# Graph network kernel: first edges of destinations by search, ScalarE carries columns in the initial pass, early loads and combination around the turnovers

## The diff under test

1. Counting stage. The histogram of the destinations is gone for sorted destinations. In its place every 32nd destination is counted (49 columns of samples), which gives for each node the line of 32 edges in which its first edge lies; 49 indirect gathers fetch these lines, and a comparison with a sum gives the exact position. This work stands between blocks 5 and 8 of the 12 blocks of the source histogram. Only unsorted destinations still run the whole histogram, in a branch (`count_by_dst`). The 49 scatters of source rows move from the end of the counting stage to the start of the placing stage.
2. Initial pass. VectorE's five small copies of a tile (into and out of the carry tiles `qc` and `vc`, and `logm` into `v`) go; ScalarE writes column 0 of a tile from the last column of the tile before, and the `logm` column.
3. Passes and turnovers. The first two tiles' rows of the next pass are loaded at the start of the turnover; waits for the last scatters move from the turnover's end into the next pass; the first half of the cross-partition combination runs at the end of an attention pass beside its last stores; within a tile of an attention pass, the scan of the queries stands ahead of the step that waits for the gathers.

```diff
             GB_T = 16
+            SG = 32
+            NS = T // SG
+            BUILD, SEARCH = 5, 8
...
-                    pool.wait_ge(firsts, 1)
+                    pool.wait_ge(line_ok, 1)
+                    nc.gpsimd.sem_inc(go, 1)
+                    for j in range(NB):
+                        nc.gpsimd.indirect_dma_start(out=lines[:, j, :], out_offset=None, in_=dst_lines,
+                                                     in_offset=bass.IndirectOffsetOnAxis(ap=line_i[:, j:j + 1], axis=0)
+                                                     ).then_inc(lines_got, 16)
+
+                    pool.wait_ge(dst_firsts, 1)
                     pool.wait_ge(rows_built, 1)
-                    nc.gpsimd.sem_inc(go, 1)
-                    pool.wait_ge(zero_s, 16 * (T // TC + 2))
+                    pool.wait_ge(zero_d, 16 * (T // TC))
                     nc.gpsimd.sem_inc(go, 1)
                     for j in range(NB):
                         nc.gpsimd.indirect_dma_start(
-                            out=fill, out_offset=bass.IndirectOffsetOnAxis(ap=first_i[0][:, j:j + 1], axis=0),
-                            in_=qn[:, j, :], in_offset=None).then_inc(filled, 16)
+                            out=filld, out_offset=bass.IndirectOffsetOnAxis(ap=first_i[1][:, j:j + 1], axis=0),
+                            in_=drow[:, j, :], in_offset=None).then_inc(filled, 16)
 
                     pool.wait_ge(table_dma, 32)
                     pool.wait_ge(dst_in, 16)
                     nc.gpsimd.indirect_dma_start(
                         out=first_d[:, :], out_offset=None, in_=dnodes,
                         in_offset=bass.IndirectOffsetOnAxis(ap=dst_i[:, 0:1], axis=0)).then_inc(first_got, 16)
-
-                    pool.wait_ge(firsts, 2)
-                    pool.wait_ge(zero_d, 16 * (T // TC))
-                    nc.gpsimd.sem_inc(go, 1)
-                    for j in range(NB):
-                        nc.gpsimd.indirect_dma_start(
-                            out=filld, out_offset=bass.IndirectOffsetOnAxis(ap=first_i[1][:, j:j + 1], axis=0),
-                            in_=drow[:, j, :], in_offset=None).then_inc(filled, 16)
                     pool.wait_ge(first_got, 16)
                     nc.gpsimd.sem_inc(go, 1)
-                    pool.wait_ge(filled, 32 * NB)
+                    pool.wait_ge(filled, 16 * NB)
...
+                    def samples():
+                        pe.wait_ge(samp_hot, 1)
+                        hold()
+                        for k in range(NS):
+                            ins = nc.tensor.matmul(samp_ps, samp_lo1[:, k, :], samp_hi1[:, k, :], start=k == 0,
+                                                   stop=k == NS - 1)
+                        ins.then_inc(samp_hist, 1)
+                        pe.wait_ge(falls_ok, 1)
+                        hold()
+                        nc.tensor.matmul(misc_ps[:, 256:257], ones[:, :], falls[:, :], start=True, stop=True
+                                         ).then_inc(falls_ok, 1)
+                        pe.wait_ge(samp_counted, 1)
+                        hold()
+                        nc.tensor.matmul(samp_tot, ones[:, :], samp_n[:, :], start=True, stop=True)
+                        nc.tensor.matmul(samp_after, after[:, :], samp_n[:, :], start=True, stop=True
+                                         ).then_inc(samp_prefix, 1)
+
+                    def following():
+                        pe.wait_ge(from_ok, 1)
+                        hold()
+                        nc.tensor.matmul(next_ps, next_in[:, :], from_d[:, 0:NB], start=True, stop=False)
+                        nc.tensor.matmul(next_ps, corner[:, :], from_d[:, 1:NB + 1], start=False, stop=True
+                                         ).then_inc(next_ok, 1)
...
+                        with pe.Fori(0, SEARCH) as i:
+                            stretch(i, GB_T)
+                        following()
+                        with pe.Fori(SEARCH, NBLK) as i:
...
+                    turn()
+                    samples()
+                    histogram()
+                    pe.wait_ge(counted, 1)
+                    hold()
+                    nc.tensor.matmul(tot_ps[:, 0:NB], ones[:, :], count[0][:, :], start=True, stop=True)
+                    nc.tensor.matmul(tot_ps[:, 64:64 + NB], after[:, :], count[0][:, :], start=True,
+                                     stop=True).then_inc(prefix, 1)
...
+                    dve.wait_ge(dst_in, 16)
+                    parts(dst_i[:, 0:T:SG], samp_lo[:, :], samp_hi[:, :], samp[:, :], 0)
+                    for out, key, n in ((samp_hi1, samp_hi, NB), (samp_lo1, samp_lo, P)):
+                        ins = nc.vector.tensor_tensor(
+                            out[:, :, :], iota_ps[:, 0:n].unsqueeze(1).broadcast_to([P, NS, n]),
+                            key[:, :].unsqueeze(2).broadcast_to([P, NS, n]), ALU.is_equal)
+                    ins.then_inc(samp_hot, 1)
+                    dve.wait_ge(prev_in, 32)
+                    c.link(nc.vector.tensor_tensor(w_key[:, :], prev_i[:, :], dst_i[:, :], ALU.is_gt))
+                    nc.vector.tensor_reduce(falls[:, :], w_key[:, :], AX, ALU.add).then_inc(falls_ok, 1)
+                    c.link(nc.vector.tensor_tensor(same_d[:, :], prev_i[:, :], dst_i[:, :], ALU.is_equal))
+                    dve.wait_ge(samp_hist, 1)
+                    nc.vector.tensor_copy(samp_n[:, :], samp_ps).then_inc(samp_counted, 1)
+                    dve.wait_ge(falls_ok, 2)
+                    c.link(nc.vector.tensor_copy(unsorted_i[:, :], misc_ps[:, 256:257]))
+                    c.link(nc.vector.tensor_single_scalar(sorted_f[:, :], misc_ps[:, 256:257], 0.0, ALU.is_equal))
+                    dve.wait_ge(samp_prefix, 1)
+                    sums(samp_tot, samp_after)
+                    c.link(nc.vector.tensor_scalar(line_f[:, :], base[:, :], -1.0, 0.0, ALU.add, ALU.max))
+                    nc.vector.tensor_copy(line_i[:, :], line_f[:, :]).then_inc(line_ok, 1)
+
+                    spans(dve, groups(lo_hot), 0, BUILD)
...
+                    spans(dve, groups(lo_hot), BUILD, SEARCH)
+                    dve.wait_ge(lines_got, 16 * NB)
+                    c.link(nc.vector.tensor_tensor(below[:, :, :], lines[:, :, :],
+                                                   node_i[:, :].unsqueeze(2).broadcast_to([P, NB, SG]), ALU.is_lt))
+                    c.link(nc.vector.tensor_reduce(tmp[:, :], below[:, :, :], AX, ALU.add))
+                    nc.vector.scalar_tensor_tensor(from_d[:, 0:NB], line_f[:, :], float(SG), tmp[:, :], ALU.mult,
+                                                   ALU.add).then_inc(from_ok, 1)
+                    dve.wait_ge(from_ok, 1)
+                    dve.wait_ge(next_ok, 1)
+                    c.link(nc.vector.tensor_tensor(count[1][:, :], next_ps, from_d[:, 0:NB], ALU.subtract))
+                    ends(1, from_d[:, 0:NB])
+
+                    spans(dve, groups(lo_hot), SEARCH, NBLK)
                     dve.wait_ge(sine, 1)
                     w.link(nc.vector.tensor_scalar(w_all[:, :], w_all[:, :], 0.5, 0.5, ALU.mult, ALU.add))
                     w.link(nc.vector.tensor_tensor(w_all[:, :], w_all[:, :], w_tmp[:, :], ALU.mult))
-                    bounds(1)
+                    dve.wait_ge(hist, 1)
+                    nc.vector.tensor_copy(count[0][:, :], hist_ps[:, 0:NB]).then_inc(counted, 1)
+                    dve.wait_ge(counted, 1)
+                    dve.wait_ge(prefix, 1)
+                    sums(tot_ps[:, 0:NB], tot_ps[:, 64:64 + NB])
+                    c.link(nc.vector.tensor_copy(seen[:, :, RT], base[:, :]))
+                    ends(0, base[:, :])
...
+                    for j in range(NB):
+                        nc.gpsimd.indirect_dma_start(
+                            out=fill, out_offset=bass.IndirectOffsetOnAxis(ap=first_i[0][:, j:j + 1], axis=0),
+                            in_=qn[:, j, :], in_offset=None).then_inc(src_filled, 16)
...
-                def turn(t):
-
+                def turn(t, back=True):
+
+                    act.wait_ge(flags_ready[t.b], t.m)
+                    act.wait_ge(v_done[t.h], t.n)
+                    act.wait_ge(so_ready[t.h], t.n)
+                    nc.scalar.sem_inc(hold, 1)
+                    nc.scalar.copy(v[t.h][:, H, 1:TC + 1], logm[:, bass.ds(t.k * TC, TC)])
+                    nc.scalar.copy(v[t.h][:, :, 0], v[1 - t.h][:, :, TC] if back else vc[:, :])
...
+                    nc.scalar.copy(qi[t.h][:, 0:GF, 0], qi[1 - t.h][:, 0:GF, TC] if back else qc[:, 0:GF])
...
-                    c.link(nc.vector.tensor_copy(q_[:, 0:GF, 0], qc[:, 0:GF]))
                     dve.wait_ge(cq_ready, t.k + 1)
                     nc.vector.tensor_tensor_scan(flat(q_[:, 0:GF, :]), flat(cq), flat(q_[:, 0:GF, :]), 0.0,
                                                  ALU.mult, ALU.add).then_inc(q_done, 1)
                     dve.wait_ge(q_done, t.k + 2)
```

(139 more changed lines are left out.)

252 lines of the change are left out of this document (152 added, 100 removed).

## What the kernel has to compute

```python
src, dst = edge_index
gate = silu(edge_attr @ F1W + F1b) @ F2W + F2b
gate = gate + (emb[atom_z[src]] * (emb[atom_z[dst]] @ adapt)).sum(-1, keepdims=True)
msg = gate * h[dst] * (cw * node_mult[dst])[:, None]          # cw: cosine cutoff of distances
h = ln(h + segment_sum(msg, src) / clip(segment_sum(node_mult[dst], src))[:, None])
for i in range(4):                                            # attention over the edges of a source
    Q, K = ln(h @ Wq[i]), ln(h @ Wk[i])
    score = (Q[src] * K[dst]).sum(-1) + 0.1 * (edge_attr * Q[src][:, :40]).sum(-1) + logm[dst]
    alpha = segment_softmax(score, src)
    aggi = segment_sum(alpha[:, None] * (h[dst] @ Wm[i]), src)
    h = ln(h + leaky(concat([h, aggi]) @ Wu[i]))
x = layernorm(x + h)
# then one normalized neighbour sum: row = src, col = dst, with self loops
x = layernorm(x + segment_sum(x[row] * norm[:, None], col))
```

## Baseline

| what | value |
|---|---|
| time, median of 3 | 14280.53 us |
| profiled execution | 14319.69 us, span 14317.8 us |
| busy share of the span | POOL 70%, DVE 48%, ACT 33%, PE 17%, PE loads 12% |
| L1482, the gathers of the attention and neighbour passes | 5988.2 us x6272 and 1479.4 us x1568 |
| L901, the scatters of the placing stage | 1531.5 us x1568, and 512.1 us idle before them, of which issue 470.2 |
| initial pass, 3000 to 3100 us | DVE 96.65, ACT 76.10, POOL 44.61 us busy; DMA share 0.87, 326 GB/s |
| DMA from 100 to 200 us (zeroing) | share 1.00, 414 GB/s |

### Its profile

One profiled execution on the slowest core, in us unless ns is written; L12 is line 12 of the kernel. 1 busy time (PEld: TensorE's weight loads), 2 busy tenths in 40 slices (PEclk: granted clock), 3 DMA queues, 4 the chain that ended last, 5 costly groups with the idle time before them and its releaser, 6 DMA issues. The chain is left out here.

```text
span 14317.8 us, 86026 instructions
## 1 busy us (share of the span) xinstructions
PE 2443.0 (17%) x17725; PEld 1715.0 (12%) x17725; DVE 6909.2 (48%) x9975; ACT 4723.5 (33%) x5307; POOL 9963.4 (70%) x10181
## 2 busy tenths in 40 slices
PE   7688888401000001000001000001000000000000
PEld 3366666300000001000001000001000000000000
DVE  8677777797444445344444344444444444211112
ACT  7566666574222222222222222222222222111111
POOL 2277777545777776777776777776777776677776
PEclk9978887655555555555555555555555555555555
DMA  8033333585333332333332333332333333111111
GB/s 323 17 117 117 117 117 116 198 322 174 92 96 95 94 94 67 94 95 94 94 94 71 91 95 94 94 94 74 89 93 94 95 95 77 37 40 40 40 40 37
DMA packets 1412762, 1438.93 MB, mean 100 GB/s; under 512 B 1074228, under 2 KB 1158900, under 8 KB 1397988
## 3 DMA queue, kind: packets, MB, share of 16 engines
q1 hardware_dynamic: 1017094, 694.29, 17.8%
q0 software_dynamic: 347104, 503.20, 14.0%
q10 hardware_dynamic: 48510, 240.90, 4.1%
HBM read 925.19 MB, written 512.45 MB: 100 GB/s over the span
## 5 line engine op out<-in xcount | busy, mean ns | idle before, releaser
L1482 POOL DMA_INDIRECT arena<-node_rows,ea x6272 | 5988.2, 955 | 2035.3 <-issue 2001.3
L1569 DVE SCALAR_TENSOR_TENSOR arena<-ea,arena 128x1120 f32<-128x1120 f32 x224 | 299.1, 1335 | 3948.5 <-DMA arena<-node_rows,ea 3948.5
L901 POOL DMA_INDIRECT edge_rows_by_src<-rows_pl,pos_pl x1568 | 1531.5, 977 | 512.1 <-issue 470.2
L1482 POOL DMA_INDIRECT arena<-source_rows,pair_i x1568 | 1479.4, 944 | 545.2 <-issue 499.1
L1620 DVE TENSOR_TENSOR_SCAN v<-banks,v 128x1421 f32<-128x1421 f32 (+1 forms) x280 | 869.7, 3106 | 1450.7 <-ACT v L1504 1443.0
L1514 ACT ACTIVATE banks<-d 128x28 f32<-128x28 f32 x224 | 44.3, 198 | 4276.7 <-DVE d L1600 4276.7
L1716 PE MATMUL banks<-ident,vc 128*49 128x128 f32 x6 | 2.5, 421 | 8228.0 <-DVE diag L1732 8228.0
L1716 PEld LDWEIGHTS banks<-ident,vc 128*49 128x49 f32 x6 | 0.9, 157 | 8229.6 <-issue 8229.6
L1526 ACT COPY so<-v 128x1372 f32<-128x1372 f32 (+1 forms) x280 | 759.8, 2714 | 181.4 <-DVE v L1620 181.4
L1575 DVE TENSOR_TENSOR_SCAN banks<-banks,qi 128x1392 f32<-128x1392 f32 x224 | 686.6, 3065 | 7.7
L1504 ACT COPY v<-arena 128x1344 f32<-128x1344 f32 x56 | 137.4, 2454 | 1315.9 <-DMA arena<-source_rows,pair_i 1315.9
(11 more groups left out here) (352 smaller groups left out, 11564.7 us busy)
## 6 DMA issues: line engine op xcount, KB each, us to landing
state_rows<-so ACTq DMA_DIRECT2D x336, 700.0 KB, 3.3
arena<-fill_rows SPq DMA_DIRECT2D x280, 672.0 KB, 11.5
ea<-edge_rows_by_src SPq DMA_DIRECT2D x224, 574.0 KB, 5.4
arena<-node_rows,ea POOLq DMA_INDIRECT x6272
er<-edge_rows_by_src SPq DMA_DIRECT2D x37, 2408.0 KB, 9.9
dst_fill_rows<-zeros_cn SPq DMA_DIRECT2D x56, 1134.0 KB
new_d_pl<-dst_fill_rows SPq DMA_DIRECT2D x196, 324.0 KB
arena<-edge_rows_by_src SPq DMA_DIRECT2D x19, 2408.0 KB, 9.8
```

The source lines that it names most:

```text
L901: nc.gpsimd.indirect_dma_start(out=wide, out_offset=bass.IndirectOffsetOnAxis(ap=pos[q][:, j:j + 1], axis=0), in_=rows[q][:, j, :], in_off ...
L1482: nc.gpsimd.indirect_dma_start(out=out, out_offset=None, in_=src, in_offset=bass.IndirectOffsetOnAxis(ap=idx, axis=0)).then_inc(m["g_lande ...
L1569: nc.vector.scalar_tensor_tensor(gh[:, :, 0:RBF], ea[h][:, :, 0:RBF], 0.1, gh[:, :, 0:RBF], ALU.mult, ALU.add).then_inc(m["rows_used"][h], 1)
```

## Measured

Change in run time: -2.9%.

The changed kernel takes 13876.29 us (median of 4 runs, 13867.39 to 13878.28), against 14284.67 us before on the same chip (median of 4, 14279.48 to 14290.65): ratio 0.9713, 95% interval 0.9696 to 0.973, which is 408 us less.

What follows compares the result with a forecast made beforehand. VectorE and TensorE were taken to pace counting, GpSimd's scatters placing, VectorE (96% busy) the initial pass, GpSimd's gathers the passes. Gains of 250, 60 and about 60 us summed to 370: 13910 us; no range, but 14530 us in the slower case.

Steps and rivals of the forecast that it cites:

- The three terms: Whole kernel: counting stage net 250 us, initial pass 60 us, five turnovers about 60 us, together 370 us less.
- the 45 us estimated to come back: Counting stage: samples, the sample histogram and comparisons were estimated to add 45 us to the path.
- the prediction's terms: Counting and placing: 238.2 us comparisons, 31.8 us idle, about 62 us destination scatters leave; source scatters come back.
- the 37 us forecast: Head of placing stage: 49 source scatters are 72 us, of which about 35 hide under the first group's computation.
- the counting term: Counting stage and head of placing stage: 332 us leave the path, some work comes back, net 250 us.
- The step: Initial pass: carry copy of 2324 ns holds a wait; a tile falls from 11.9 to 10.8 us, 60 us over 56 tiles.
- three steps: Five turnovers: nearly all of an 8.8 us row-load wait, earlier scan 3.5 us, early combination 2 us, about 60 us together.
- The third step: Turnovers: the early combination gives 2 us at each.
- The strongest way to slower: Passes: VectorE holds up two more gathers in each of 280 tiles, 1.1 us each, losing 616 us, to 14530 us.

## Looking back

### Why the prediction was right, and where its terms were off

The whole came out near the forecast: 13910 us were forecast, and the kernel takes 13876.29. The three terms, for the counting stage, the initial pass and the turnovers, were forecast at 250, 60 and 60 us. With each part of the change run alone against a kernel before of 14282.74 us they measured 265, 80 and 37 us, 382 in all, and 408 together. Of the 26 us that the whole has more, 7 lie in the initial pass (93.7 us shorter in the trace of the whole, 86.5 with its part alone); part of the rest is luck with slow gathers (below: 16 in the trace of the whole, 22 to 29 with the parts alone, 1.0 us each), and the remainder is open.

**The main cause is the histogram that went.** With the counting part alone the kernel took 14017.71 us, 265 us less. The destination histogram's 196 comparisons (238 us, and 32 us idle before them) and the time of the 49 scatters behind them (62 us) left the path. The first scatter of the placing stage moved from 697.9 to 429.9 us in the traces of the full change. By the timeline, the search was ready in time: the 49 line gathers start from 87.0 to 146.9 us, and VectorE turns to them at 247.68 us without a wait and is done with the edges at 256.2:

```profile
247.68 1.78 DVE L607 TENSOR_TENSOR below_cn<-lines_cn,node_i_cn 128x1568 f32<-128x1568 int32 x1
249.50 1.79 DVE L609 TENSOR_REDUCE tmp_cn<-below_cn 128x49 f32<-128x1568 f32 x1
```

What came back ahead of the end of the source histogram is 57 us (its scatter positions were ready at 299.0 us before and are ready at 356.5 now), in which 20.5 us are one wait that nobody had counted:

```profile
48.06 1.79 DVE L563 TENSOR_TENSOR w_key_cn<-prev_i_cn,dst_i 128x1568 f32<-128x1568 int32 x1 [20.54 <-DMA prev_i_cn<-in_dst_cols]
```

The order check of the destinations needs one of the last loads queued, and the check now stands ahead of the first histogram. So the 45 us estimated to come back were 57. More than that was won behind it: from the positions of the sources to the first placing scatter it was 399 us before (299.0 to 697.9) and is 73 now (356.5 to 429.9), 325 us less where the prediction's terms (332 us removed, 37 us back for the source scatters) make 295. The kernel before, from the positions of the sources (L502) to the first placing scatter (L901):

```profile
298.84 0.19 DVE L502 CAST first_i<-tmp_cn 128x49 int32<-128x49 f32 x1
...
321.78 1.23 DVE L470 TENSOR_TENSOR lo_cn<-iota_b,lo_d_cn 128x1024 bf16<-128x1024 bf16 x1 [0.33 <-DVE same_d L545]
...
662.01 0.97 POOL L325 DMA_INDIRECT dst_fill_rows<-drow_cn,first_i  x1 [0.30 <-issue]
...
680.88 0.14 DVE L1019 MEMSET f1w_pl<- 80x96 f32 x1 [80.88 <-PEq L86]
...
697.87 0.97 POOL L901 DMA_INDIRECT edge_rows_by_src<-rows_pl,pos_pl  x1 [34.89 <-DVE rows_pl L1071]
```

The changed kernel, from the positions of the sources to the first source scatter:

```profile
356.32 0.19 DVE L540 CAST first_i<-tmp_cn 128x49 int32<-128x49 f32 x1
365.42 0.14 DVE L1186 MEMSET f1w_pl<- 80x96 f32 x1 [8.90 <-PEq L86]
...
366.02 0.98 POOL L1055 DMA_INDIRECT fill_rows<-qn,first_i  x1 [19.63 <-POOLq L86]
```

The sum had left out 32 us that went too: 23 us of key preparation ahead of the destination comparisons, and 9 us of edge weights and bounds behind them. The change of stages, from the last result of the counting stage to VectorE's first step of the placing stage, fell from 18 us to 9. Against this the source scatters cost more than the 37 us forecast: they took 64 us (366.0 to 429.9) where 72 had been set, but they hide only the first group's computation, 17 us (680.9 to 697.9 in the kernel before), and not 35. The 35 us of idle time ahead of the first placing scatter held the change of stages as well. So the counting term came out near by luck in part: 41 us of gains that were left out stood against 23 us of costs set too low.

**The initial pass: the direction was right, the bound was wrong, the size was a quarter too small.** The step said that VectorE's copy of a carry column, 2.32 us for 49 elements, holds a wait, and that a tile would fall from 11.9 only to 10.8 us, near a floor of 10.3 us that the DMA share of 0.87 sets. The wait was there: with GpSimd's second step left out, the copy took 0.21 us. But DMA sets no floor at 10.3 us. That same kernel moved the same bytes in 9.9 us a tile, at 391 GB/s where the kernel before had 326 and the zeroing of tables 414. What bounds the changed pass in most tiles is ScalarE: its round of copies takes 10.15 us, and one more copy of 0.87 us on it made the tile 11.0 us. DMA is close behind: in 400 us of the changed pass VectorE waits for the load of edge rows in 28 of 39 tiles, 38 us in all, and in the few tiles in which ScalarE then waits for VectorE's scan a tile takes up to 11.8 us. So a tile takes 10.26 us on average and the pass lost 80 us in time when this part ran alone, 86 to 94 us in the traces, not 60. The prediction took the bytes to grow with the DMA share (0.87 to 1.00 is 15% more), and they grew by 20%; why is not shown.

**The turnovers: 60 us were forecast, 37 measured alone, and the gain of one of three steps was eaten up.** The forecast had three steps, a row load of 8.8 us, an earlier scan of 3.5 and an early combination of 2, over five turnovers. Only the three gaps between attention passes can have all three in full: ahead of the first turnover stands the initial pass, whose scan and combination are not moved, and in the last one the row load gave only 2 to 3 us. These gaps fell from 175 to 164 us, and the first and the last turnover by 6 to 7 us. The rows loaded ahead gave 8.5 us in each of the three gaps (last transfer to first gather, 9.8 us before and 1.3 after). The scan of the queries ahead of the wait gave 3.4 us (last gather to the end of the last scan, 20.1 and 16.7). The third step, the early half of the combination, was to give 2 us. It runs early, but the data that follows it comes late. The timeline of the changed kernel, first gap between attention passes:

```profile
5222.37 2.98 SPq L2028 DMA_DIRECT2D ea<-edge_rows_by_src  x2
5223.06 0.94 POOL L1890 DMA_INDIRECT fx<-state_rows,fix_i  x1 [22.89 <-POOLq L1622]
...
5228.10 0.16 DVE L1950 TENSOR_TENSOR fm<-fx,banks 128x1 f32<-128x1 f32 x1 [7.38 <-DMA fx<-state_rows,fix_i]
...
5230.66 0.99 POOL L1895 DMA_INDIRECT state_rows<-fx,fix_i  x1 [6.66 <-DVE fx L1958]
```

The loads ahead are issued at the very moment when a single gather fetches the row that the combination mends. That gather takes 4.9 to 5.4 us to land in the four turnovers ahead of an attention pass, where two loads of 574 KB go with it; in the kernel before it took 2.4 to 2.8. In the three gaps the row's way back takes 3.8 us instead of 2.2. From the last scan's end to the first gather of the node sums it is 19.4 us, where it was 17.6. The early half is done 7.4 us before its data lands, and the loads took back what it won. The turnover ahead of the neighbour pass serves as a check: it has the same early half, but its two loads ahead are of 28 KB each.

```profile
11670.09 0.81 SPq L2028 DMA_DIRECT2D pair_i<-edges_by_dst  x2
11670.79 0.94 POOL L1890 DMA_INDIRECT fx<-state_rows,fix_i  x1 [22.99 <-POOLq L1622]
11673.31 0.15 DVE L1950 TENSOR_TENSOR fm<-fx,banks 128x1 f32<-128x1 f32 x1 [4.78 <-DMA fx<-state_rows,fix_i]
...
11675.87 1.00 POOL L1895 DMA_INDIRECT state_rows<-fx,fix_i  x1 [4.14 <-DVE fx L1958]
```

There the gather lands in 2.4 us, and the row goes back 5.1 us behind the gather's start, where it was 7.0 before: the early half is worth the 2 us forecast when the gather is not slowed. (The way back took 4.6 us there instead of 2.2, so this turnover did not keep them either; why is not shown.) A run with the large loads issued later was not made.

**The strongest way to slower did not come.** The prediction named more gathers held up by VectorE's steps, two a tile. The mechanism exists but is no part of the change: a gather that begins just behind VectorE's multiply takes 2.05 instead of 0.94 us, and ends 0.8 us after the multiply. In the profiled execution before 62 of 6272 did, after 16, and 46 us of the profiled difference of 445 us come from it; the timed runs differ by 408 us. The profiled execution of the kernel before was itself above all of its timed runs (14319.69 against at most 14299.28 on any chip). Other kernels with the old order of steps had 21, 22 and 29 slow gathers, others with the new order 19, 25 and 48, so the order does not decide.

**The two waits between VectorE and GpSimd beside what is stated of them.** For the carry copy, the Trainium skill's page "SBUF — State Buffer", section "Who interferes with whom", states that a VectorE copy in a mode with two ports and a GpSimd instruction exclude each other: "Whoever issues first gets the shared pair for the whole instruction". The traces agree: the copy ended with GpSimd's step (3008.71 and 3008.64 us), and took 0.21 us once that step was gone. The same section states that a VectorE instruction with two SBUF inputs contends with a GpSimd instruction that reads SBUF. The gathers, whose offsets lie in an SBUF tile, took 2.05 us behind the two-input multiply and so agree with it in one direction; in the other order, a gather at 5821.16 us and the multiply at 5821.23, the multiply took its usual 1.33 us, so there the trace shows no wait of VectorE.

### What to carry to other kernels

A tiny VectorE copy that takes microseconds can hold a wait within the instruction, as the one here did: compare its end with the end of GpSimd's instruction beside it, and move the copy to ScalarE or away from GpSimd's time. Once a stage is freed of its bound, find the next one by adding a known copy to the engine in question, since a DMA share near 1 doesn't prove that DMA bounds. Loads moved ahead are better issued behind the short transfers on the critical chain, as a single small gather landed in 4.9 to 5.4 us beside two loads of 574 KB here and in 2.4 us beside two of 28 KB; and before a difference of two profiles is explained, check that each profile's own time agrees with its kernel's timed runs.

### What the runs showed of the hardware

- A gather on GpSimd behind VectorE's multiply of two SBUF tiles takes over 2 us instead of 0.94 when it begins 0.05 to 0.13 us after it (214 of 214 in eight traces), and 0.94 us when it begins less than 0.04 us after it or ahead of it. It then ends 0.8 us after the multiply. This lottery was worth 1.0 us for each gather, 16 to 62 times in four passes.
- DMA moved 326 GB/s at a share of 0.87, 382 at 0.99, 391 at 1.00, and 316 at 1.04 with pieces of 524 bytes: the share of busy time doesn't scale with the bytes.
- A VectorE copy of 128x49 elements beside GpSimd's addition on SBUF tiles took 2.33 us and ended with it; with the addition left out it took 0.21 us.
- A single gather landed in 4.9 to 5.4 us beside two loads of 574 KB, and in 2.4 us beside two of 28 KB.
- With the load cut to 131 of 172 columns the tile got no shorter (10.39 us against 10.26).
